# Two-layer block, eight cores: front of the first attention, masks of the recurrent mixing and four smaller parts reordered or moved to other engines

### What is the reference?

```python
x = x + attn0(cond(x, f, f, w0, u0, c))      # 16 heads of 16, causal softmax
x = x + ffn0(cond(x, f, f, w1, u1, c))       # top 2 of 8 experts
x = x + attn1(cond(x, f, f, w2, u2, c))      # RWKV, 32 heads of 8
x = x + ffn1(cond(x, f, f, w3, u3, c))       # fp8 inputs and weights

def cond(r, k, v, w, u, time_emb):
    tf = sigmoid(sum(time_emb)); decay = exp(-exp(w)) * (0.5 + 0.5 * tf)
    ek = exp(min(k, 30)); ekv = ek * v
    # nf, df: a = a * decay + ekv, b = b * decay + ek over tokens; nb, db: the same backwards
    euk = exp(min(u + k, 30))
    num = nf + nb - ekv + euk * v; den = df + db - ek + euk
    return sigmoid(r) * num / max(den, 1e-8) * (0.8 + 0.2 * tf)

def attn0(x):
    att = q @ k.T / sqrt(16) + causal; return softmax(att) @ v @ Wo.T

def ffn0(x):
    logits = x.reshape(-1) @ switch_w.T + switch_b      # over all 256 tokens
    gate, top = top_k(softmax(logits), 2)
    o = sum_k gate_k * (gelu(xh @ w1[top_k] + b1) @ w2[top_k] + b2)   # xh: x in 16 pieces of 16 channels
    return (x + o) @ w3.T + b3

def attn1(x):
    xx = shifted(x) - x; xk, xv, xr, xg = (x + xx * maa for maa in (k, v, r, g))
    # per head: y[i] = sum_j (r_i . k_j) * W[i, j] * v_j, with
    # W = decay ** (i - j - 1) for i > j, faaaa for i == j, 0 otherwise
    return groupnorm(y) * gamma_beta * silu(xg @ Wg.T) @ Wo.T
```

### What does the change do?

Six parts change together.

1. The decay rates and the condition come in a transfer of their own (`lead`), ahead of the other small inputs; the clip and the exponential of f are done by halves, and the clips of the mixing's rates go from VectorE to GpSimd.
2. min(u + f, 30) is no longer added on VectorE. ScalarE computes it as 30 - Relu(30 - u - f) in two passes for each gate, and then the exponential. GpSimd's sums for the second gate go into the scan buffers.
3. In the first attention the projections of the first channel half start while the second is in work; the causal mask is put only where a block needs one, and a wide unit's other half starts with the scores themselves, which are now computed by halves of 128. The value projection stands behind the row scores, in two banks, and the second turn of maxima inside the first column scores. Scans of later gates move to other places.
4. The masks of the mixing lie by pairs of heads. ScalarE computes one row of 128 powers for each pair; the rows go to memory in DRAM, and one transfer reads them back to all partitions, each shifted by one place, after the weighted sums.
5. W3 is applied once to the sum of z1 and the experts' output, which VectorE forms, instead of to both.
6. The centred value weights of the mixing come from four matmuls with a constant matrix and a copy by ScalarE, instead of two operations on VectorE; the conversion `wbf` goes to ScalarE.

The diff, cut to its core:

```diff
...
             sp.dma_start(w8[:], d["w8"]).then_inc(s["in_w8"], 16)
             sp.dma_start(iscale_bf[:], d["iscale"]).then_inc(s["in_iscale"], 16)
 
+            sp.dma_start(rows[:, 0:P], d["own_rows"]).then_inc(s["rows_out"], 16)
+            sp.wait_ge(s["pairs"], 2)
+            sp.dma_start(rows[:, P:2 * P], pairs[:]).then_inc(s["rows_out"], 16)
+            sp.wait_ge(s["rows_out"], 32)
+            sp.wait_ge(s["av_full"], len(GROUPS))
+            sp.dma_start(wmask[:].rearrange("p g t e -> p g (t e)"),
+                         bass.AP(rows.tensor, 0, [[2, P], [4 * P, H1 // 2], [1, 2 * P]])).then_inc(s["wmask"], 16)
+
             sp.wait_ge(s["out_ready"], 1)
             sp.dma_start(d["out"], out[:]).then_inc(s["out_left"], 16)
...
+
+            pool.wait_ge(s["scan_done"], SCANS_DONE[1, 0])
+            f, b = fwds[1], bwds[1]
+            link(G.tensor_tensor(f[:, 1], f[:, 1], b[:, 1], ALU.add))
+            pool.wait_ge(s["euk"], 2)
+            link(G.tensor_tensor(f[:, 1], f[:, 1], eu[:, 1, 1], ALU.add))
+            G.tensor_scalar(f[:, 1], f[:, 1], 1e-8, None, ALU.max).then_inc(s["den_max1"], 1)
...
-
-            def own_tokens(n):
-                h0, h1 = OWN_HEADS[n]
-                pool.wait_ge(s["wmask"], h1)
-                pool.dma_start(wmask[:, h0:h1].rearrange("p h t -> p (h t)"), d["own"][:, h0 * P:h1 * P],
-                               accum_op=ALU.add).then_inc(s[f"own_token{n}"], 16)
-
...
+            pool.wait_ge(s["front_scans"], 1)
+            pool.wait_ge(s["rec"], 1)
+            pool.wait_ge(s["den_max1"], 1)
+            G.tensor_tensor(eu[:, 1, 0], eu[:, 1, 0], rec[:, 1], ALU.mult)
+            G.tensor_tensor(eu[:, 1, 1], f[:, 1], rec[:, 1], ALU.mult).then_inc(s["rec_used"], 1)
+            pool.wait_ge(s["euk"], 3)
+            G.tensor_tensor(eu[:, 2, 0], eu[:, 2, 1], fk[:], ALU.mult).then_inc(s["eukv"], 1)
+            pool.wait_ge(s["rec"], 2)
+            pool.wait_ge(s["eukv"], 2)
...
-            def decay_mask(h0, h1):
-
-                for h in range(h0, h1):
-                    A.activation(wmask[:, h], const("negd"), ACT.Exp, scale=lam[:, h:h + 1]).then_inc(s["wmask"], 1)
-
...
+            def own_keys(short, dst, keys, l):
+
+                for k in range(NB):
+                    last = A.activation(short[:, k], keys[:, k], ACT.Relu, scale=-1.0, bias=room[:, 2 * l + k:2 * l + k + 1])
+                link(last)
+                A.activation(dst, short, ACT.Exp, scale=-1.0, bias=most).then_inc(s["euk"], 1)
+
+            act.wait_ge(s["room"], 1)
...
-            def own_keys(l):
-                act.wait_ge(s["u_added"], l + 1)
-                A.activation(eu[:, l, 1], eu[:, l, 0], ACT.Exp).then_inc(s["euk"], 1)
...
-            act.wait_ge(s["lam"], 1)
-            act.wait_ge(s["in_consts"], 16)
-            decay_mask(0, 8)
...
 
             heads("q", qe, 0, 4, False)
             heads("k", ke, 0, 5, True)
-            own_keys(1)
             heads("q", qe, 1, 4, False)
             heads("k", ke, 1, 5, True)
+            act.wait_ge(s["lam"], 1)
+            act.wait_ge(s["in_consts"], 16)
+            for n in range(2):
+                A.activation(pairs[:, :, n], const("negi")[0:H1 // 2], ACT.Exp,
+                             scale=lamc[0:H1 // 2, NB + n:NB + n + 1]).then_inc(s["pairs"], 1)
             for k in range(NB):
                 A.activation(wp[:, k], const("negi"), ACT.Exp, scale=lamc[:, k:k + 1])
             A.activation(dk[:], lam, ACT.Exp, scale=const("negj")).then_inc(s["decay_rows"], 1)
-            decay_mask(8, 13)
-            act.wait_ge(s["v_full"], 1)
+            act.wait_ge(s["in_fown"], 16)
+            own_keys(eu[:, 2, 0], eu[:, 2, 1], fk, 2)
+            own_keys(own_eukv, own_euk, fown, 3)
+
+            def values(t):
+                act.wait_ge(s["v_full"], t + 1)
+                A.activation(vaug[:, t, :, 0:D0], bk(V_BANK[t])[:, 0:C].rearrange("p (h c) -> p h c", h=H0),
+                             ACT.Copy).then_inc(s["vaug"], 1)
+
             act.wait_ge(s["vaug_ones"], 1)
-            A.activation(vaug[:, :, :, 0:D0], bk(4).rearrange("p (s h c) -> p s h c", s=TB, h=H0),
-                         ACT.Copy).then_inc(s["vaug"], 1)
-            own_keys(2)
-            decay_mask(13, 22)
-            act.wait_ge(s["u_added"], 4)
-            A.activation(own_euk[:], own_eukv[:], ACT.Exp).then_inc(s["euk"], 1)
             act.wait_ge(s["den_max1"], 1)
-            reciprocal(rec[:, 1], eu[:, 1, 1])
-            decay_mask(22, 28)
+            reciprocal(rec[:, 1], fwds[1][:, 1])
+            values(0)
+            values(1)
             exponentials(0)
-            decay_mask(28, H1)
             exponentials(1)
...
-            A.activation(zF[:, 0], bk(4)[:, 0:T], ACT.Identity, bias=b2s[:]).then_inc(s["experts0"], 1)
...
+            def scores(dst, kind, kb, base, left, right, masked_at, order, ready, amid=lambda: None):
 
                 n = 2 * P if kind == "wide" else P
-                for g in range(RG - 1, -1, -1):
-                    if g == 0:
-                        ready()
-                    mm(four(base + g, n), identb, mask[kind].unsqueeze(1).to_broadcast([P, 512 // n, n]), start=True,
-                       stop=False)
+                for g in order:
+                    ready(g)
+                    mm(four(base + g, n)[:, :, masked_at[kind]], identb,
+                       (later if masked_at is LATER else later_turned).unsqueeze(1).to_broadcast([P, 512 // n, P]),
+                       start=True, stop=False)
                 blocks = [(kb, e) for e in range(2)] if kind == "wide" else [(c, e) for c in range(NB) for e in range(2)]
                 for b, (c, e) in enumerate(blocks):
-                    for g in range(RG):
-                        rows = slice(32 * g, 32 * g + 32)
-                        last = mm(four(base + g, n)[:, b], left(rows, e, c), right(rows, e, c), start=False,
-                                  stop=(b == len(blocks) - 1), tile_position=(32 * g, 0))
+                    if b == 1:
+                        amid()
+                    for part in range(n // P):
+                        at = slice(part * P, part * P + P)
+                        for g in range(RG):
+                            rows = slice(32 * g, 32 * g + 32)
+                            last = mm(four(base + g, n)[:, b, at], left(rows, e, c), right(rows, e, c)[:, at],
+                                      start=False, stop=(b == len(blocks) - 1 and part == n // P - 1),
+                                      tile_position=(32 * g, 0))
                 last.then_inc(s[dst], 1)
 
             def keep_warm(n, at=7):
...
-            project("q", 0, 4)
-            project("k", 0, 5)
-            project("q", 1, 6)
-            project("k", 1, 7)
+            pe.wait_ge(s["z0"], 1)
+            project("q", 0, 4, 0)
+            project("k", 0, 5, 0)
+            pe.wait_ge(s["bwd_num0"], 2)
+            mm(bk(3)[:, 0:T], ident, bwds[0][:, 0, 1], start=False, stop=True).then_inc(s["num_sum0"], 1)
+            project("q", 1, 6, 0)
+            project("k", 1, 7, 0)
+            pe.wait_ge(s["z0"], NB)
+            project("q", 0, 4, 1).then_inc(s["q_full"], 1)
+            project("k", 0, 5, 1).then_inc(s["k_full"], 1)
...
+            def values(t):
                 for k in range(NB):
-                    last = mm(bk(4)[:, t * C:(t + 1) * C], z0[:, k, t * P:(t + 1) * P], mat("v0")[:, k],
+                    last = mm(bk(V_BANK[t])[:, 0:C], z0[:, k, t * P:(t + 1) * P], mat("v0")[:, k],
                               start=(k == 0), stop=(k == NB - 1))
...
+                if g == RG - 1:
+                    pe.wait_ge(s["heads"], 4)
+
+            row_scores(0, range(RG), heads_out)
             pe.wait_ge(s["heads"], 8)
-            row_scores(1, lambda: pe.wait_ge(s["vaug"], 1))
-            pe.wait_ge(s["max_done"], 2)
-            row_scores(2, lambda: None)
+            row_scores(1, range(RG), lambda g: None)
+            row_scores(2, range(RG), lambda g: pe.wait_ge(s["max_done"], g // 2 + 1))
+            pe.wait_ge(s["max_done"], 3)
+            values(0)
             turned_max(0)
-            column_scores(0)
-            turned_max(1)
-            column_scores(1)
-            pe.wait_ge(s["probs"], 2)
-            column_scores(2)
-
-            pe.wait_ge(s["probs"], 4)
+            values(1)
+
+            def turned_in(g):
+                if g == 0:
+                    pe.wait_ge(s["max_in"], 1)
+                if g in (1, 2):
+                    pe.wait_ge(s["vaug"], g)
+
+            def turned_in_odd(g):
+                if g == 0:
+                    pe.wait_ge(s["max_in"], NB)
+
+            column_scores(0, (3, 1, 0, 2), turned_in, lambda: turned_max(1))
+            column_scores(1, (3, 2, 1, 0), turned_in_odd)
+            column_scores(2, range(RG), lambda g: pe.wait_ge(s["probs"], g // 2 + 1))
+
             for n in range(len(GROUPS)):
```

(111 more changed lines are left out.)

192 lines of the change are left out of this document (79 added, 113 removed).

### What did one profiled run look like?

The page is one execution under the profiler, slowest core; times in us unless marked ns, Lnnn a source line. Parts: engine busy times, 40 slices in busy tenths (PEclk is TensorE's granted clock), DMA queues, the critical chain, the costliest instruction groups (busy, mean ns, idle before and its releaser), DMA issues.

```text
span 81.0 us, 1748 instructions; the slowest of 8 cores (80.1 to 81.0 us)
## 1 busy us (share of the span) xinstructions
PE 67.6 (83%) x651; PEld 44.8 (55%) x651; DVE 67.3 (83%) x170; ACT 51.7 (64%) x120; POOL 23.9 (29%) x32
## 2 busy tenths in 40 slices
PE   4994498689999779999899999999799999877120
PEld 1332275277656336455776656538497897766010
DVE  0069999999995997999699978899899898965780
ACT  0650645959999996999849974556826059569200
POOL 7200000000099999990382000000000640084000
PEclk9999999999999999999999999999999999999955
DMA  0619899999895000005999960000000000000001
GB/s 1 198 7 250 214 273 288 331 340 348 258 376 180 4 0 0 0 0 69 190 202 223 219 138 4 8 0 0 0 0 0 8 0 0 8 0 4 0 0 65
DMA packets 2458, 8.51 MB, mean 105 GB/s; under 512 B 530, under 2 KB 1298, under 8 KB 1938
## 3 DMA queue, kind: packets, MB, share of 16 engines
q1 hardware_dynamic: 1872, 6.17, 25.1%
q0 software_dynamic: 288, 2.10, 13.2%
q10 hardware_dynamic: 290, 0.14, 0.6%
HBM read 8.27 MB, written 0.13 MB: 104 GB/s over the span
## 4 chain that ended last, share of the span: by engine, by line
PE 46%; DVE 30%; ACT 11%; DMA 5%; issue 4%; DVEq 0%
ACT probs L463 5%; DMA small<-in_small 5%; DVE bwd_even L962 4%; PE bank L583 4%; PE bank L624 4%; PE bank L828 3%; DVE fwd_even L964 3%; DVE row_max L1064 3%; PE bank L577 3%; PE bank L858 3%; PE bank L839 3%; PE bank L657 2%; PE bank L696 2%; PE bank L751 2%; PE bank L822 2%
## 5 line engine op out<-in xcount | busy, mean ns | idle before, releaser
L413 ACT ACTIVATE wmask<-consts,numbers 128x128 f32<-128x128 f32 x32 | 9.9, 392 | 0.8 <-DVE numbers L1035 0.8
L407 ACT ACT_TABLE_LOAD x6 | 7.7, 1283 | 2.4 <-issue 2.3
L330 POOL TENSOR_TENSOR eu<-eu,fk 128x512 f32<-128x512 f32 x2 | 2.9, 1463 | 19.8 <-DVE bwd_odd L962 19.8
L577 PE MATMUL bank<-consts_bf 128*128 128x512 bf16 x24 | 6.7, 381 | 0.6 <-DVE q_heads L1071 0.4
L383 POOL TENSOR_TENSOR fwd_odd<-fwd_odd,bwd_odd 128x256 f32<-128x256 f32 x1 | 0.6, 633 | 20.3 <-PE bank L858 20.3
L964 DVE TENSOR_TENSOR_SCAN fwd_even<-numbers,seq 128x256 f32<-128x256 f32 x8 | 6.5, 823 | 0.0
L590 PE MATMUL bank<-still 128*128 128x512 bf16 x15 | 5.6, 540 | 1.1 <-POOL still L318 1.1
L463 ACT ACTIVATE probs<-bank 128x1024 f32<-128x1024 f32 x6 | 5.8, 1021 | 0.8 <-PE bank L583 0.8
L1256 DVE TENSOR_TENSOR probs<-bank,wmask 128x1024 f32<-128x1024 f32 x4 | 4.8, 1220 | 0.6 <-PE bank L858 0.6
L962 DVE TENSOR_TENSOR_SCAN bwd_even<-seq,numbers 128x255 f32<-128x255 f32 x8 | 5.1, 661 | 0.0
L962 DVE TENSOR_TENSOR_SCAN bwd_odd<-seq,numbers 128x255 f32<-128x255 f32 (+1 forms) x8 | 5.1, 669 | 0.0
(11 more groups left out here) (246 smaller groups left out, 182.1 us busy)
## 6 DMA issues: line engine op xcount, KB each, us to landing
switch<-in_switch SPq DMA_DIRECT2D x1, 2048.0 KB, 15.6
wmask<-in_own POOLq DMA_DIRECT2D x2, 1024.0 KB, 12.2
weights<-in_weights SPq DMA_DIRECT2D x1, 1280.0 KB, 18.0
weights<-in_weights SPq DMA_DIRECT2D x1, 768.0 KB, 7.0
weights<-in_weights SPq DMA_DIRECT2D x1, 512.0 KB, 10.3
consts<-in_consts SPq DMA_DIRECT2D x1, 405.5 KB, 7.9
fk<-in_fside SPq DMA_DIRECT2D x1, 256.0 KB, 3.5
x<-in_x SPq DMA_DIRECT2D x1, 256.0 KB, 4.0
```

The source lines that it names most:

```text
L407: A.add_instruction(mybir.InstLoadActFuncSet(name=nc.get_next_instruction_name(), act_func_set_id=which))
L413: A.activation(wmask[:, h], const("negd"), ACT.Exp, scale=lam[:, h:h + 1]).then_inc(s["wmask"], 1)
L577: mm(four(base + g, n), identb, mask[kind].unsqueeze(1).to_broadcast([P, 512 // n, n]), start=True, stop=False)
```

### How fast was the old version?

| | |
|---|---|
| time, median of 3 runs | 82.48 us (82.44 to 82.48) |
| profiled execution | 82.76 us, its slowest core spans 81.0 us (80.1 to 81.0) |
| granted TensorE clock, mean by core | 0.972 to 0.991 |
| chain that ended last | PE 46%, VectorE (DVE) 30%, ScalarE (ACT) 11%, DMA 5%, issue 4% |

### Did it help?

The edit saved 4.1% of the run time.

The changed kernel takes 79.17 us (median of 4 runs, 79.0 to 79.23); beside it the kernel before took 82.48 us (82.44 to 82.55). The ratio is 0.9588, with a 95% interval of 0.9577 to 0.9600: 3.3 us less. In some executions, of either kernel, cores show a lower granted clock and the time is some per cent longer; ratios are taken without the slowest of these. The slowest core's span falls from 81.0 to 77.4 us.

A forecast was written before the change was run, and what follows sets the result against it. VectorE was taken to bound the kernel up to the first attention, then ScalarE; gains of 3.9, 0.4, 0.6 and 1.0 us, together about 5.9, less about 0.9 given back, led to 77.5 us, range 75.8 to 79.9.

The forecast's parts named there:

- up to the column scores: From the start to the first attention's column scores: less VectorE work, no wait for narrow scores, smaller first transfer; 3.9 us gained.
- the earlier transfer of the decay rates: At the start: small operations on the decay rates and the smaller first transfer add perhaps 0.6 us of gain.
- ScalarE is the chain behind that: After the column scores in the first attention: ScalarE, no longer VectorE, was taken as the chain.
- the four that stood on the chain: Between the first attention's probabilities: ScalarE's four mask exponentials go, 1.16 us.
- The stage of the probabilities: First attention: four mask exponentials go, but turned maxima and a scan stand amid or ahead of column scores; 0.4 us kept.
- one forward scan leaves the stretch before z1, 0.6 us: Before the gated input of router and experts: one forward scan fewer there, 0.6 us gained.
- W3, the projection behind the experts, applied once: In the experts: fewer matmuls, against a new VectorE sum of about 0.35 us; 1.0 us net gain.
- 0.9 us that the prediction had given back: Deducted from the gain: halves of scores with twice the weight loads, added Relu passes, GpSimd's denominator gating value copies; about 0.9 us.
- the tail: From the recurrent mixing to the end: the same work and time expected, no gain.
- The strongest way to the other side: Strided mask read taking twice as long, about 4.9 us more, and maxima inside column scores, 0.8 us; about 82.9 us.
- the feared doubling for the stride of two: In the mixing: VectorE's four mask products of 1220 ns taking twice as long by the strided read, about 4.9 us more.

### Why was the prediction right in its direction and range, and where it missed?

**The main cause of the measured gain was named rightly.** The kernel was bound by VectorE up to the point where the row maxima are added to the queries, and the change takes work off VectorE there. The changed kernel took 79.17 us against 82.48, 3.3 us less. The forecast was 3.9 us up to the column scores; the step begins 3.46 us earlier (25.86 for 29.32 us). With the additions of u (a per-channel term added to the keys f of each gate) alone put back on VectorE the kernel took 81.18 us instead of 79.17, 2.0 us more. With the value projection alone put back between the score blocks VectorE waited 1.68 us for the narrow scores, where it now waits for none, and the fastest run took 80.73 us. The two prices make 3.6 us, more than the whole gain, so they are not to be added up with the rest; no run put both back. Nor did one put back alone the projections by halves and the fewer causal masks, by which TensorE has the first scores ready when VectorE comes for them at 20.12 us, or the earlier transfer of the decay rates, with which the first scan begins 0.51 us earlier (0.6 forecast).

**That ScalarE is the chain behind that**, as the prediction has it, holds for the kernel before. In the changed kernel the chain of waits goes through TensorE from 20.24 to 35.4 us without a gap; ScalarE's probabilities run beside it, without a gap too, from 29.12 to 34.8 us.

**What made it possible was not in the sum.** I priced the mask exponentials by the four that stood on the chain, 1.16 us. With all 32 put back into ScalarE's queue the kernel took 86.64 us, and the ratio to the kernel before rose from 0.9588 to 1.0418, 6.8 us. The additions moved into the time that the masks had left. The low granted clock that came with it is probably part of that price: TensorE idled 3.29 us, and on the slowest core, which spans 84.2 us, the clock was 0.50 from 30 to 36 us; on the core that spans 81.9 us it was low only from 31.5 to 35 us. The Trainium skill, "TensorE: Matmul & The Clock Gate", section "What's actually happening", names two states, 1.2 and 2.4 GHz, the slower one behind idle time. The trace agrees: 0.50 behind the 3.29 us of idle time.

**The stage of the probabilities** came out near the forecast: the first probabilities lose 1.0 of the 3.46 us, of which the maxima turned inside the column scores take 0.59 us of TensorE, and without the four mask exponentials it is given back by the output projection, where 3.99 us are gained, 0.5 more than at the queries against 0.4 forecast. This is read from the traces; no run separates it.

**The step that failed is "one forward scan leaves the stretch before z1, 0.6 us"**, z1 being the gated input of the router and the experts. Instead of 0.6 us gained, 1.05 us were lost (3.99 gained at the output projection, 2.94 at the router's matmuls), 1.65 us in all. I had looked at VectorE's list there and left out two things:

1. TensorE. The four products that centre the value weights (0.89 us) and a sum that stood ahead of the output projection before were put behind it, and TensorE works without a gap from 38.59 us to the router's end at 44.66 us.
2. GpSimd. Its products for the second gate now wait until VectorE's scans are through (34.81 us), so that two for the third gate, behind them in its queue, run from 37.27 us and lie beside VectorE's two quotients. These take 0.41 us each undisturbed, and 0.90 and 1.48 us there.

Each of these fills the same time:

| kernel | output projection to router, us | time, us |
|---|---|---|
| before | 3.04 | 82.48 |
| changed | 4.09 | 79.17 |
| centring alone moved behind the router | 3.94 | 79.16 |
| the two GpSimd products alone cut to 2 of 256 tokens | 4.08 | 79.75 |
| both | 3.19 | 78.13 |

With both, the ratio to the kernel before fell from 0.9588 to 0.9468, 1.0 us. That settles the lost microsecond as two parallel chains of nearly equal length. It holds for the two together; no run separates the centring from the sum that moved with it.

**GpSimd beside VectorE** did the same elsewhere. With GpSimd's wait for VectorE's scans taken away its products ran beside scans, three of which took 4.0 us instead of 1.9, and the kernel took 80.31 us. Instructions with one operand in SBUF or none did not change. The product with the masks, of scores in PSUM and masks in SBUF, took 1.23 us with GpSimd idle (at 63.89 us) and two took 2.35 us with GpSimd at work from 60.01 us on. The row maxima took 1.20 to 1.23 us each, all of them with GpSimd at work. The Trainium skill, "SBUF — State Buffer", section "Who interferes with whom", says that a VectorE instruction with two SBUF inputs contends with a GpSimd instruction that reads SBUF, and one with at most one, outside the two-port modes, does not. The trace agrees: quotients (0.41 to 1.48 us) and scans (0.67 to 1.70 us) have two operands there, the product with the masks (1.2 us each with and without GpSimd) has one, and the maxima read a bank of PSUM.

**W3, the projection behind the experts, applied once** was forecast at 1.0 us, the second term that missed. It gave 0.4 us at most: that much is gained between the router's start and the sigmoid. The work behind the experts' products fell only from 2.63 us (54.20 to 56.83) to 2.11 us (51.36 to 53.47), as the new VectorE sum took 0.49 us and not 0.35, and now stands on the path, where before ScalarE's copy of the experts' output (0.47 us) ran beside matmuls. The matmuls that left the place between the experts' two products became idle time: TensorE now waits 0.57 us there for the first gelu. No run put this part back alone.

**That the time came into the range was in part luck.** Between the two traces 3.60 us were gained of the 5.0 forecast. The stretch up to the queries (0.4), the one before the router (1.65) and W3 (0.6) fell short by 2.7 us together. What offset this were 0.9 us that the prediction had given back for twice the weight loads, ScalarE's added passes and GpSimd's denominator, and the probabilities (0.1) and the tail (0.2), which brought more than forecast. Of the 0.9 us no run shows a price; whatever they cost is already in the starts measured.

**The strongest way to the other side was added up wrongly.** To the likeliest 77.5 us it adds 4.9 and 0.8 us, which is 83.2 us and not 82.9. And the 4.9 us count all four products with the masks, while it puts two or three on the path, 2.4 to 3.7 us; on the chain of waits before stands none of them.

**The masks read in pairs** cost nothing: the product took 1221 ns instead of 1220, so the feared doubling for the stride of two did not come. Their transfer of 2 MB began at 35.7 us and took 15.8 us; the first product, at 59.97 us, waited for TensorE's scores and not for it.

**The tail** gave 0.23 us that I had not forecast (3.60 gained at the end, 3.37 at the sigmoid). In the trace before, a VectorE product there begins at 73.62 us, 0.47 us after ScalarE's result that it waits for, about when GpSimd's last product ends (73.70 us). In the changed kernel GpSimd ends at 69.60 us, and the same product begins 0.09 us after ScalarE's result, at 69.88 us. That GpSimd held it is read from the traces and was not tried.

### What carries over to other kernels?

Cost a stage by the list of every engine that feeds its next step, not by the one that bounded it before: moving work off the bound brings the second chain up, and here two of nearly equal length hid each other, so that removing either alone gained nothing. When a single removal gives zero though the chain of waits names it, remove the next candidate together with it before calling the first one wrong. And where VectorE has two operands in SBUF, count on its losing time to GpSimd: here two quotients took 1.6 us more and three scans 2.1 us more beside GpSimd's products, while products with one operand in PSUM lost nothing. The place for GpSimd's work is beside such instructions or in VectorE's waits.

### What did the runs show of the hardware that I had not expected?

- A quotient of 128x256 on VectorE took 1.48 us instead of 0.41 beside a GpSimd product, and a scan 1.70 instead of 0.67. The profile shows this as longer instructions of VectorE and not as a wait. GpSimd's own products took 1.65 us instead of 1.27 beside the scans, but 1.28 and 1.26 us beside the quotients.
- Reading the second operand with a stride of two elements in fp32 cost 1 ns in 1220.
- With the mask exponentials back, a gap of 3.29 us on TensorE was followed by a granted clock of 0.50 in the middle of a kernel that otherwise held 1.00 there: on the slowest core from 30 to 36 us, on another, with the same gap, from 31.5 to 35 us.
- With the value projection back between the scores, TensorE had gaps of 0.83 and 0.85 us, and in the profiled run one core of eight then had a granted clock of 0.52 from 28.5 to 31.5 us and a span of 80.2 us, the others 1.00 and 78.6 to 79.0 us.
